# A graph network layer on one core: lanes built in two steps, weighting on VectorE, and a slot's first head tile ahead of the near sums

**Profiler page.** How to read it: one execution, slowest core, us unless ns; L and a number is a source line. 1 busy time by engine, 2 the same in 40 slices (tenths; PEclk the granted TensorE clock), 3 DMA queues, 4 the chain that set the end, 5 groups by cost and what they waited for, 6 DMA issues and landing times.

```text
span 1410.3 us, 42353 instructions
## 1 busy us (share of the span) xinstructions
PE 1261.6 (89%) x14442; PEld 892.9 (63%) x14442; DVE 1001.7 (71%) x3458; ACT 777.6 (55%) x2349; POOL 1053.3 (75%) x1073
## 2 busy tenths in 40 slices
PE   3578899998898999999999999999999999999775
PEld 2355567665666766666676676675676677768554
DVE  5797678887765886568868676867767866774344
ACT  7836455656463565545646565655655655654332
POOL 7777777777777777777777777777777777777771
PEclk9556999999999999999999999999999999999988
DMA  6476756555555555555533334343343433334431
GB/s 202 121 200 184 209 170 173 159 159 150 159 155 151 153 161 161 148 161 157 152 110 107 106 112 115 112 110 109 106 113 107 111 109 110 106 110 117 116 110 31
DMA packets 217719, 190.87 MB, mean 135 GB/s; under 512 B 25347, under 2 KB 183025, under 8 KB 217505
## 3 DMA queue, kind: packets, MB, share of 16 engines
q1 hardware_dynamic: 181908, 116.05, 27.8%
q0 software_dynamic: 34144, 70.00, 19.0%
q10 hardware_dynamic: 1452, 2.10, 0.5%
HBM read 181.64 MB, written 6.40 MB: 133 GB/s over the span
## 4 chain that ended last, share of the span: by engine, by line
PE 42%; POOL 27%; issue 11%; DMA 7%; DVE 6%; ACT 5%; SPq 3%; ACTq 1%; DVEq 0%
POOL rows L801 27%; PE chunk_ps L1641 11%; PE tile_ps L1626 11%; DMA rows<-in_x_dram,src_s 4%; PE near_ps L1601 3%; DMA head_attr<-in_attr_dram 2%; PE near_ps L1613 2%; PE dense_ps L1661 2%; PE group_ps L1591 2%; PE dense_ps L1688 2%; PE dense_ps L1678 2%; PE group_ps L1581 2%; SPq L697 1%; PE dense_ps L1653 1%; ACT weighted L1362 1%
## 5 line engine op out<-in xcount | busy, mean ns | idle before, releaser
L801 POOL DMA_INDIRECT rows<-in_x_dram,src_s x1067 | 1052.2, 986 | 326.2 <-issue 316.8
L1387 ACT ACTIVATE big<-tile_ps 128x294 f32 (+3 forms) x716 | 312.4, 465 | 211.4 <-PE tile_ps L1626 178.7
L1626 PE MATMUL tile_ps<-keys,lanes 128*128 128x392 bf16 (+3 forms) x2148 | 403.8, 321 | 26.2 <-DVE keys L1107 14.2
L1362 ACT ACTIVATE weighted<-onehot,weight_s 128x32 f32<-128x32 f32 x1068 | 255.1, 310 | 178.6 <-DVE onehot L875 172.2
L1641 PE MATMUL chunk_ps<-big 128*64 128x128 f32 x4508 | 332.7, 284 | 0.0
L1103 DVE SCALAR_TENSOR_TENSOR lanes<-ramp,lane_t,parts_t 128x384 bf16<-128x384 f16 x496 | 301.6, 608 | 7.2 <-PE tile_ps L1626 6.7
L1641 PEld LDWEIGHTS chunk_ps<-big 128*64 128x64 f32 x4508 | 241.9, 138 | 91.9 <-issue 91.9
L1626 PEld LDWEIGHTS tile_ps<-keys,lanes 128*128 128x128 bf16 x2148 | 179.2, 100 | 184.4 <-issue 79.8
L1118 DVE TENSOR_TENSOR big<-big,tile_ps 128x98 f32 x473 | 156.0, 330 | 142.3 <-ACT big L1387 132.0
L1371 ACT ACTIVATE staged<-near_ps 128x256 f32<-128x256 f32 (+1 forms) x267 | 113.1, 424 | 193.2 <-PE near_ps L1613 187.0
L1128 DVE TENSOR_TENSOR area<-area,group_ps 128x128 f32 (+11 forms) x267 | 86.5, 324 | 180.2 <-PE group_ps L1591 178.7
(11 more groups left out here) (206 smaller groups left out, 1072.2 us busy)
## 6 DMA issues: line engine op xcount, KB each, us to landing
attr_sb<-in_attr_dram SPq DMA_DIRECT2D x1032, 64.0 KB
head_attr<-in_attr_dram SPq DMA_DIRECT2D x124, 256.0 KB
rows<-in_x_dram,src_s POOLq DMA_INDIRECT x1067
big<-in_x_dram SPq DMA_DIRECT2D x13, 448.0 KB
out_dram<-hT SPq DMA_DIRECT2D x30, 192.0 KB
attr_sb<-in_attr_dram SPq DMA_DIRECT2D x8, 256.0 KB
plane_i<-in_dst_dram ACTq DMA_DIRECT2D x1, 780.0 KB, 6.5
plane_i<-in_src_dram SPq DMA_DIRECT2D x1, 780.0 KB, 6.6
```

What stands on the lines that cost most here:

```text
L801: pool.indirect_dma_start(rows[:, i % ROWS_RING, c, :], None, x, bass.IndirectOffsetOnAxis(ap=src_s[:, i, c:c + 1], axis=0)).then_inc(gath ...
L1362: ins = S.activation(weighted[:, i % 2, s, :], onehot[:, i % 2, s, :], ACT.Copy, scale=weight_s[:, i, s:s + 1])
L1387: S.activation(A[:, half_of[c], :, bass.ds(at + (node + skip), n - skip)], product[:, :, skip:n], ACT.Copy).then_inc(tile_copied, 1)
L1626: ins = T.matmul(tile_ps[v % TILE_BANKS][:, 0:n * BLOCKS], lanes[:, k % TILE_RING, r, :], keys[:, k % TILE_RING, node * BLOCKS:(node + n) ...
```

**Timings so far.**

| | before |
|---|---|
| time, median of 3 | 1408.05 us (1407.2 to 1410.7) |
| profiled execution, its time and span | 1412.1 us, 1410.3 us |
| TensorE matmul busy | 1261.6 us, 89% |
| VectorE busy | 1001.7 us, 71% |
| ScalarE busy | 777.6 us, 55% |
| GpSimd busy | 1053.3 us, 75%: 1067 gathers, 1052.2 us, mean 986 ns |
| first gather starts, last gather starts | 3.00 us, 1379.25 us |
| 800 to 900 us: TensorE, VectorE, ScalarE, GpSimd | 98.52, 69.53, 56.85, 76.14 us of 100 |
| `lanes` on VectorE | 496 x 608 ns |
| `keys` on VectorE | 496, mean 377 ns |
| `onehot` on VectorE, 128 x 128 f32 | 267 x 284 ns |
| `weighted` on ScalarE | 1068, busy 255.1 us |

**Task.**

```python
# x (12500, 128); 200000 edges sorted by dst; edge_attr (200000, 128); edge_weight (200000,)
agg0 = segment_sum(edge_weight[:, None] * (x @ w)[src], dst, 12500)
x    = layernorm(x + relu(agg0 + b))
agg1 = segment_sum(edge_attr, dst, 12500)
h    = relu(concat([x, agg1]) @ W1.T + b1)          # 256 wide
x    = layernorm(x + h @ W2.T + b2)
```

**Modification.**

- `lanes`: VectorE makes one bf16 one-hot (`lane_hot`, two buffers), and ScalarE multiplies it by each of the three weight parts (`make_lanes`). TensorE waits for both `keys` and `lanes`.
- `weighted`: one multiplication on VectorE for a slot, in place of four scaled copies on ScalarE.
- The first head tile of a slot: on TensorE between `place(i - 1)` and `near(i)`, on ScalarE ahead of `copy_near`, on VectorE ahead of the slot's other work that follows the adding of sums.
- The bias of a unit is written by one matmul over its blocks instead of one for each block.

```diff
@@ -384,6 +384,7 @@
         rows = sbuf("rows", [P, ROWS_RING, SLOTS, D])
         head_attr = sbuf("head_attr", [P, HEAD_ATTR_RING, SLOTS, D])
         onehot = sbuf("onehot", [P, 2, SLOTS, NEAR])
+        lane_hot = sbuf("lane_hot", [P, 2, P], BF16)
         weighted = sbuf("weighted", [P, 2, SLOTS, NEAR])
         attr_onehot = sbuf("attr_onehot", [P, 2, SLOTS, NEAR])
         staged = sbuf("staged", [P, 2, 3, D])
@@ -876,6 +878,13 @@
                                 local_s[:, i, :].unsqueeze(2).to_broadcast([P, SLOTS, NEAR]), ALU.is_equal
                                 ).then_inc(onehot_ready, 1)
 
+            def weigh(i):
+
+                dve.wait_ge(onehot_ready, i + 1)
+                V.tensor_tensor(weighted[:, i % 2, :, :], onehot[:, i % 2, :, :],
+                                weight_s[:, i, :].unsqueeze(2).to_broadcast([P, SLOTS, NEAR]), ALU.mult
+                                ).then_inc(weighted_ready, 1)
+
             def make_place(i):
 
                 wait(dve, group_ready, i - 1)
@@ -1100,9 +1109,8 @@
                 t = tile_seq[k]
                 g, s = t // SLOTS, t % SLOTS
                 wait(dve, tile_ready, first_piece[max(0, k - TILE_RING + 1)])
-                V.scalar_tensor_tensor(lanes[:, k % TILE_RING, :, :],
-                                       ramp[:, 0:P].unsqueeze(1).to_broadcast([P, PARTS, P]), lane_t[:, g, s:s + 1],
-                                       parts_t[:, :, g, s:s + 1].to_broadcast([P, PARTS, P]), ALU.is_equal, ALU.mult)
+                wait(dve, lanes_ready, k - 1)
+                V.tensor_scalar(lane_hot[:, k % 2, :], ramp[:, 0:P], lane_t[:, g, s:s + 1], None, ALU.is_equal)
                 n = nodes_of_tile(t) * BLOCKS
                 V.tensor_scalar(keys[:, k % TILE_RING, 0:n], ramp[:, 0:n], key_t[:, g, s:s + 1], None, ALU.is_equal
                                 ).then_inc(keys_ready, 1)
@@ -1207,15 +1215,30 @@
                 wait(dve, u.store, u.stored)
                 normalise(1, u, u.x2, x2_ready)
 
-            made = 0
+            made = [0]
             bases = attr_bases = None
             shift_for = shifts_of(dve)
+
+            def add_tiles(first, end):
+
+                for k in range(first, end):
+                    while made[0] < min(TILES, k + TILE_RING):
+                        make_keys(made[0])
+                        made[0] += 1
+                    add_tile(k, shift_for(tile_seq[k]))
+
+            dve.wait_ge(first_weight_loaded, 16)
+            weigh(0)
             dve.wait_ge(area_zeroed, 1)
             for i in range(SLOTS_ALL):
                 if i + 1 < NS:
                     make_onehot(i + 1)
                 if i < NS:
                     make_place(i)
+                if i + 1 < NS:
+                    if i + 1 == EARLY:
+                        dve.wait_ge(weight_ready, SLOTS)
+                    weigh(i + 1)
                 if i - 7 in unit_at:
                     norm_1(unit(unit_at[i - 7]))
                 if i - 2 in unit_at:
@@ -1236,6 +1259,8 @@
                         make_chunk_place(chunk_in[i + 1])
                     if i in chunk_in:
                         add_chunk(chunk_in[i])
+                if i < NS:
+                    add_tiles(tiles_in[i][0], min(tiles_in[i][0] + 1, tiles_in[i][1]))
                 if i == 0:
                     turn_dst()
                 if 1 <= i <= 2:
@@ -1279,11 +1304,7 @@
                         dve.wait_ge(x_loaded, 16 * X_LOADS)
                     residual_0(unit(unit_at[i - 1]))
                 if i < NS:
-                    for k in range(*tiles_in[i]):
-                        while made < TILES and made < k + TILE_RING:
-                            make_keys(made)
-                            made += 1
-                        add_tile(k, shift_for(tile_seq[k]))
+                    add_tiles(tiles_in[i][0] + 1, tiles_in[i][1])
 
             wide = of_wide(dve)
             with dve.If(wide > 0):
@@ -1355,13 +1376,15 @@
             S.dma_start(plane_w[0:TAIL, MAIN:], weight_tail).then_inc(weight_loaded, 16)
             act.preload_act_table(ACT.Sqrt)
 
-            def weigh(i):
-
-                act.wait_ge(onehot_ready, i + 1)
-                for s in range(SLOTS):
-                    ins = S.activation(weighted[:, i % 2, s, :], onehot[:, i % 2, s, :], ACT.Copy,
-                                       scale=weight_s[:, i, s:s + 1])
-                ins.then_inc(weighted_ready, 1)
+            def make_lanes(k):
+
+                t = tile_seq[k]
+                g, s = t // SLOTS, t % SLOTS
+                act.wait_ge(keys_ready, k + 1)
+                for r in range(PARTS):
+                    ins = S.activation(lanes[:, k % TILE_RING, r, :], lane_hot[:, k % 2, :], ACT.Copy,
+                                       scale=parts_t[:, r, g, s:s + 1])
+                ins.then_inc(lanes_ready, 1)
 
             def copy_near(i):
 
@@ -1416,8 +1439,6 @@
             for k in range(2):
                 ins = S.activation(area[:, k, :], zero[:, 0:1].to_broadcast([P, AREA]), ACT.Copy)
             ins.then_inc(area_zeroed, 1)
-            act.wait_ge(first_weight_loaded, 16)
-            weigh(0)
             for sb, dram in ((w0_sb[:, :], w0), (w1_sb[:, :, :], w1), (b1_sb[:, :], b1), (w2_sb[:, :, :], w2)):
                 S.dma_start(sb, dram).then_inc(params_loaded, 16)
             for r in range(PARTS):
@@ -1472,12 +1493,27 @@
                 S.activation(chunk_staged[:, :], chunk_ps[:, 0:D], ACT.Copy).then_inc(chunk_copied, 1)
 
             shift_for = shifts_of(act)
+
+            laned = [0]
+
+            def copy_tiles(first, end):
+
+                for k in range(first, end):
+                    if k == 0:
+                        act.wait_ge(shifts_ready, 1)
+                    while laned[0] < min(TILES, k + 2):
+                        make_lanes(laned[0])
+                        laned[0] += 1
+                    if k in first_of_half:
+                        act.wait_ge(A_zeroed, first_of_half[k])
+                    copy_tile(k, shift_for(tile_seq[k]))
+                    while laned[0] < min(TILES, k + TILE_RING):
+                        make_lanes(laned[0])
+                        laned[0] += 1
+
             for i in range(SLOTS_ALL):
-                if i + 1 < NS:
-                    if i + 1 == EARLY:
-                        act.wait_ge(weight_ready, SLOTS)
-                    weigh(i + 1)
                 if i < NS:
+                    copy_tiles(tiles_in[i][0], min(tiles_in[i][0] + 1, tiles_in[i][1]))
                     copy_near(i)
                 if i == 0:
                     act.wait_ge(dst_loaded, 16 * (2 + FILLS))
@@ -1512,12 +1548,7 @@
                 if i - 4 in unit_at:
                     relu(unit(unit_at[i - 4]), 0)
                 if i < NS:
-                    for k in range(*tiles_in[i]):
-                        if k == 0:
-                            act.wait_ge(shifts_ready, 1)
-                        if k in first_of_half:
-                            act.wait_ge(A_zeroed, first_of_half[k])
-                        copy_tile(k, shift_for(tile_seq[k]))
+                    copy_tiles(tiles_in[i][0] + 1, tiles_in[i][1])
                 if i - 1 in unit_at:
                     deviate(0, unit(unit_at[i - 1]))
                 if i - 6 in unit_at:
@@ -1617,6 +1648,7 @@
             def tile(k):
 
                 pe.wait_ge(keys_ready, k + 1)
+                pe.wait_ge(lanes_ready, k + 1)
                 for piece, (node, n) in enumerate(pieces(tile_seq[k])):
                     v = first_piece[k] + piece
                     if v >= TILE_BANKS:
@@ -1643,14 +1675,18 @@
                 if lo < hi == PAIRS:
                     ins.then_inc(chunk_ready, 1)
 
+            def bias_of_blocks(layer, n):
+
+                return bias_parts[:, layer, :].unsqueeze(1).to_broadcast([P, n, D])
+
             def z(u):
 
                 wait(pe, sums_added, u.need)
                 wait(pe, s_ready[1], u.through)
+                T.matmul(u.ps[0][:, 0:u.nb * P], unit_rows[:, :], bias_of_blocks(0, u.nb), start=True, stop=False)
                 for c in range(u.nb):
                     to = u.ps[0][:, c * P:(c + 1) * P]
-                    T.matmul(to, unit_rows[:, :], bias_parts[:, 0, :], start=True, stop=False)
-                    ins = T.matmul(to, u.sums0[:, c * P:(c + 1) * P], w0_sb[:, :], start=False, stop=True)
+                    ins = T.matmul(to, u.sums0[:, c * P:(c + 1) * P], w0_sb[:, :], start=False, stop=(c == u.nb - 1))
                 ins.then_inc(z_ready, 1)
                 for k in range(HALVES):
                     if apart(u, k):
@@ -1681,17 +1717,20 @@
             def y(u):
 
                 pe.wait_ge(hT_ready, HALVES * u.before + HALVES)
+                T.matmul(u.ps[4][:, 0:u.nb * P], unit_rows[:, :], bias_of_blocks(1, u.nb), start=True, stop=False)
                 for c in range(u.nb):
                     to = u.ps[4][:, c * P:(c + 1) * P]
```

(13 more changed lines are left out.)

**Estimate beforehand.** The prediction took GpSimd's gathers to bound the kernel: 1067 at 0.986 + 0.30 us make 1372 us, some 30 us of dense tail follow, and the change in gather length counts as zero. It forecast 1406 us, range 1394 to 1423.

**After the run.** Slower: a run takes 2.7% more time than it did.

| | before | after |
|---|---|---|
| time, median | 1407.91 us (1407.2 to 1410.7) | 1447.09 us (1445.22 to 1450.78) |
| ratio after/before | | 1.0273, 95% interval 1.0255 to 1.0291 |
| profiled execution, span | 1410.3 us | 1443.4 us |
| VectorE, ScalarE busy | 1001.7, 777.6 us | 878.0, 932.6 us |
| gathers busy; mean; idle before them | 1052.2 us; 986 ns; 326.2 us | 1022.0 us; 958 ns; 389.4 us |

TensorE's mean granted clock was 0.943 of full speed in the profiled execution before and 0.950 after, so the clock did not make the loss.

The account below looks back on a forecast made before the run.

Parts of the forecast that it names:

- What bounds the kernel: Whole kernel: GpSimd's back-to-back gathers bound it, 1067 at 0.986 + 0.30 us making 1372 us, then some 30 us of tail.
- What the moves cost in engine time: Per 200 us: VectorE loses 46.8 us, gains 10 and 11; ScalarE loses 39.2, gains 69, reaching about 72% busy.
- beside that path: Work moved between VectorE, ScalarE and TensorE: it touches no gather and lies beside the path of the gathers.
- the rival: TensorE's tiled slots: lanes passing through two engines add waits that hold gathers back, about 1430 us; slower overall 0.30.
- The condition that the prediction gave: TensorE's some 240 tiled slots: 0.1 us more waiting in each, beyond what the ring of five gathered groups hides.
- The new place of the first tile: First head tile moved forward in a slot: covers waits for staged rows, of which TensorE has few.
- The gathers' length: GpSimd's gathers: 0.98 us beside tiles, 0.95 without; at most 32 us to regain, zero taken, 5 to 8 us either way.
- Weighting on VectorE and the bias matmul: VectorE gains 40 weightings, 11 us per 200 us; TensorE saves two of three bias matmuls, a microsecond or less in the tail.

**Why the prediction was wrong.**

**What bounds the kernel: right for the kernel before, not after the change.** The prediction held that 1067 gathers, back to back, and some 30 us of tail make the time. Before, the last gather starts at 1379.25 us with 31 us behind it. With weighting on VectorE, the single bias matmul and the lanes on VectorE, narrowing that one VectorE operation from three parts to one shortened the gathers from 1050.9 to 1025.8 us, left their idle time at 326 us and brought the kernel to 1384.27 us (1408.05 before on the same chip). After the change the last gather starts at 1412.21 us, again with 31 us behind it, but the gathers no longer run through: 101 times, 93.5 us in all, GpSimd waited for TensorE's near sums.

**What the moves cost in engine time: nearly right, and not the question.** The prediction took 69 us of ScalarE for lanes and 72% busy between 800 and 1000 us; the trace shows 72.4 us, and ScalarE 64.66 and 70.79% busy in the two halves. One lane copy of 128 columns took 394 ns, or 326 ns of busy time (485.5/1488), against the assumed 0.30. On VectorE the short comparison was taken at half its size: 10 us for 77, and 20.2 us for 74 in the trace. The Trainium skill, ScalarE: Activation LUTs, section "What ACT_TABLE_LOAD costs", puts an activation with one pointer operand at about 280 ns and 0.833 ns for each column; by that 128 columns are 387 ns, an estimate that the trace's 394 ns agrees with.

**The step that failed: "beside that path".** The prediction moved the lanes beside the path of the gathers, read ScalarE's 72% as room, and set aside as a rival, with 1430 us, that TensorE would wait in the tiles and so hold the gathers back. That is what happened, at 1447.09 us. The main cause of the loss is the time of the three lane copies on ScalarE: with the lanes back on VectorE and all else as changed the kernel took 1410.63 us, the time of before (1411.14 us on the same chip). It is their length and not the passing through two engines, which the rival named: with the way over ScalarE kept but one copy of three made, which TensorE used in all three products (parts two and three are left out of the sums), it took 1385.52 us, and with that one part made on VectorE 1384.27 us.

The price is not ScalarE's share of busy time but what stands in line. For each tile the three copies put 0.98 us between VectorE's keys and TensorE's product: 85 of TensorE's waits in tiles, 64.9 us, end 0.10 to 0.15 us after the third copy, and before 65 of these lanes ScalarE had been idle. The copies also stand in front of the copy of the near sums: between 60 and 1280 us TensorE waited 29.6 us for the copied sums in place of 6.2. In the same stretch TensorE's waits for what ScalarE and VectorE make for tiles and sums grew from 36 to 92 us. It was 96% busy before from 700 to 1250 us (529.44 of 550) and just ahead of the gathers; its waits for gathered rows, which were its slack, fell from 31.5 to 6.9 us. So 25 of the 56 us were hidden. All its waits in this stretch together grew by 34 us, and the span by 33. The condition that the prediction gave (0.1 us more in each of some 240 tiled slots, beyond what is hidden) was met: 34 us in 240 slots is 0.14 us in each.

VectorE's waits for ScalarE's copies of tiles doubled too (132.0 to 274.1 us), but they do not measure the loss: with one part of the lanes made on VectorE they were 185.1 us, at 1384.27 us. Whether they made TensorE's waits longer is not shown.

**The new place of the first tile.** The prediction expected it to cover waits for staged rows. It made them: 6.2 us between 60 and 1280 us before, 29.6 after. Alone it is harmless (1410.63 us with the lanes on VectorE), and with lanes on ScalarE it raises the loss from 1.0% (1426.29 us with the old order) to 2.7%, since ScalarE copies the first tile and makes lanes ahead of the near sums. With those lanes made behind the copy of the near sums the kernel took 1429.2 us, 1.4% above the one before, and TensorE's waits for staged rows were 1.8 us.

**The gathers' length: mis-sized.** The prediction called the wide lane operation harmless to the gathers, from a few overlaps seen in the trace, and took zero. It was not: without it the mean gather went from 986 to 958 ns, 30.2 us in all. The overlaps misled because it matters which of the two starts first: 84 gathers that started 0.1 to 0.4 us into a wide lane operation took 1173 ns on average, and 160 in whose first 0.4 us one started took 952. The last gather starts 33.0 us later, which is 63.2 us more idle time less 30.2 us of shorter gathers. That sum is an account and not a proof that the loss would have been 63 us otherwise: a gather that waits for TensorE gains nothing by being short.

**Weighting on VectorE and the bias matmul.** Alone they left the time at 1410.2 us, ratio 0.9996 (0.9983 to 1.001), with the gathers at 985 ns: next to nothing, as forecast.

The range, 1394 to 1423 us, took the rival as unlikely. TensorE, 97% busy from 800 to 1000 us, said that two engines set nearly the same pace, and that a new wait of the second had little room before it would show.

**What to carry to other kernels.**

When two engines run at nearly the same pace, time moved to a third engine with room is not free. Ask where the moved work stands between what one engine makes and what the pacing engine waits for: here 0.98 us in each tile cost 2.7%, 0.40 us cost nothing, and ScalarE was 65% busy over the span in the first case. Ask also what stands behind it in its own engine's order, and make what is needed for later tiles after what is needed now. A deeper ring of lanes, so that they are made further ahead, was not tried. Read a wait's end from the times of the instructions and not from its name alone, and judge an engine's interference with another by taking the suspected operation away, or by sorting all overlaps by which instruction started first.

**What the runs showed of the hardware.**

Most gathers take close to the shortest time, and what VectorE does beside them raises the mean. The gathers before and after (count, then minimum, median and maximum in ns, first and last start):

```profile
L801 POOL DMA_INDIRECT rows<-in_x_dram,src_s x1067: 941/947/1632, 3.0 to 1379.2; - x178
```

```profile
L803 POOL DMA_INDIRECT rows<-in_x_dram,src_s x1067: 938/944/1365, 3.0 to 1412.2; - x178
```

The median hardly moves. 221 gathers took over 1.0 us before and 87 after, the longest 0.7 us above the shortest before.

Which gathers those are depends on the start. Before, 84 gathers started 0.1 to 0.4 us after the start of a wide lane operation (384 columns, 608 ns), and they took 1173 ns on average; 160 that were running when one started, in their first 0.4 us, took 952. With 128 columns (342 ns) the 102 gathers that started 0.1 to 0.4 us into it took 984 ns.

The inputs of that operation are two tiles in SBUF and a column. The Trainium skill, SBUF — State Buffer, section "Who interferes with whom", says that a VectorE instruction with two SBUF inputs contends with a GpSimd instruction that reads SBUF. The lanes agree with that: 384 columns beside 985 ns of mean gather, 128 columns beside 961. The weighting has two SBUF inputs as well, but is short: adding 267 of it, 76.1 us, left the mean at 985 (986 before). A gather that starts right behind the start of one is longer there too (14 within 0.1 us after the change, 1046 ns on average), but these are few. Why only the gather that starts second is longer is not shown.
